# Rows transposed on VectorE from 128-byte runs, and both contexts from whole fp32 operands, in a four-layer graph network

### What is the reference?

```python
x = layernorm(x + L0(x, adj))        # masked attention, 12 heads of 32
x = layernorm(x + L1(x, adj))        # two convolutions, one after the other
x = layernorm(x + L2(x, adj, adj))   # attention with output projection
x = layernorm(x + L3(x, adj))        # one convolution

# a convolution of one graph, h is 128 x 384
u = h @ h.T / sqrt(384)
delta = softmax(u) * adj
attn = delta / (delta.sum(-1, keepdims=True) + 1e-10)
left, self_, right = h @ Wl.T + bl, h @ Ws.T + bs, h @ Wr.T + br
ctx = upper(attn) @ left + diag(attn)[:, None] * self_ + lower(attn) @ right
o = relu((ctx - mean(ctx)) / sqrt(var(ctx) + 1e-12) * gain + shift)
```

### What does the change do?

A pair's rows are now loaded by four DMAs, one for each group of 32 partitions, in runs of 32 features (128 bytes), so that partition 32b + r of `x_in` holds, for each of the three blocks of 128 features, features 32b to 32b + 31 of rows r, 32 + r, and so on. One VectorE transpose in blocks of 32 by 32 then gives `hT`, the rows with features on the partitions, for the whole pair; the six TensorE transposes are gone. ScalarE makes `xT_hi` from `hT` by one copy of the pair, and `xT_lo` is one subtraction on VectorE (in a convolution) or on GpSimd (in attention). `xT_hi` and `xT_lo` are doubled, and the rows are made ready during the step before, in attention two pairs ahead. In a convolution both contexts are now two products of whole fp32 operands, and the splitting of `dT` and of the sides is gone.

```diff
+    square_view = lambda a: a.rearrange("g q d -> (g q) d").rearrange("(j n i) (c b e) -> j b i c n e", i=SQ, n=G2 // SQ, c=C, e=SQ)
...
-        x_in = [sb(f"x_in{s}", [128, 2, D]) for s in range(2)]
+        x_in = [sb(f"x_in{s}", [128, C, G2 // SQ, SQ]) for s in range(2)]
...
-        xT_hi = sb("xT_hi", [128, C, G2], FP32R)
-        xT_lo = sb("xT_lo", [128, C, G2], FP32R)
+        xT_hi = [sb(f"xT_hi{s}", [128, C, G2], FP32R) for s in range(2)]
+        xT_lo = [sb(f"xT_lo{s}", [128, C, G2], FP32R) for s in range(2)]
...
-        def run_pairs(eng, step, unrolled=2):
...
+        def run_pairs(eng, step, unrolled=2, tail=2):
...
+        def rows_of(ph, j):
+
+            if isinstance(j, int) and j >= PAIRS:
+                return (PHASES[ph["p"] + 1], j - PAIRS) if ph["p"] + 1 < len(PHASES) else (None, None)
+            return ph, j
+
+        def previous_rows(ph, j, back):
+
+            if isinstance(j, int) and j < back:
+                return (PHASES[ph["p"] - 1], j - back + PAIRS) if ph["p"] else (None, None)
+            return ph, j - back
 
...
-                hold(sp, rows_transposed, 2 * (J - 1))
+                hold(sp, rows_transposed, J - 1)
                 if ph["p"] > 0:
                     for g in range(2):
                         sp.wait_ge(stored[g], 16 * (J - PAIRS + 1))
-                sp.dma_start(x_in[s][:, :, :], pair_view(ph["src"])[j]).then_inc(x_loaded[s], 16)
+                for b in range(128 // SQ):
+                    sp.dma_start(x_in[s][b * SQ:(b + 1) * SQ, :, :, :], square_view(ph["src"])[j, b]).then_inc(x_loaded[s], 16)
...
-                    if isinstance(i, int) and i >= PAIRS - 2:
-                        nph, nj = PHASES[ph["p"] + 1] if ph["p"] + 1 < len(PHASES) else None, i + 2 - PAIRS
-                    if nph:
+                    nph, nj = rows_of(ph, i + 2)
+                    if ph["kind"] == "attention":
+                        if not is_last(i):
+                            load_x(*rows_of(ph, i + 3), 1 - s)
+                    elif nph:
                         load_x(nph, nj, s)
...
-            def transpose_rows(ph, j, s, banks, frees, graphs=(0, 1)):
-
-                J = j + PAIRS * ph["p"]
-                pe.wait_ge(x_loaded[s], slot_count(J, s))
-                for g in graphs:
-                    for free, count in frees[g]:
-                        hold(pe, free, count)
-                    for c in range(C):
-                        last = nc.tensor.transpose(banks[g][:, c * 128:(c + 1) * 128],
-                                                   x_in[s][:, g, c * 128:(c + 1) * 128], ident[:, :])
-                    last.then_inc(rows_transposed, 1)
...
+                    if start and before:
+                        pe.wait_ge(dT_ready, 2 * PAIRS * (before["k"] + 1))
+                    q_free = [[(v_ready, 2 * J - 1)], [(v_ready, 2 * J)]]
+                    ahead = opening and main and ph["masked"]
+                    if opening:
+                        pe.wait_ge(xT_hi_ready, i + 2 + P0)
+                        pe.wait_ge(xT_lo_ready, i + 2 + P0)
+                    if ahead:
+                        opening_qk(o, 0, q_in_psum, q_free, start, (0,))
...
-                    n = 2 * I + g
-                    pe.wait_ge(hT_ready, n + 1)
+                def products_of_rows(i, I, g):
+                    n = 2 * I + g
+                    pe.wait_ge(rows_transposed, i + 1 + PAIRS * ph["p"])
                     hold(pe, dT_ready, n - 1)
                     for c in range(C):
...
-                    n = 2 * I + g
-                    pe.wait_ge(hT_hi_ready, n + 1)
-                    pe.wait_ge(hT_lo_ready, n + 1)
+                def project(i, I, s, g, first):
+                    xT = {"hi": xT_hi[s], "lo": xT_lo[s]}
+                    pe.wait_ge(xT_hi_ready, i + 1 + PAIRS * ph["p"])
+                    pe.wait_ge(xT_lo_ready, i + 1 + PAIRS * ph["p"])
                     frees = {("left", 0): (sides_ready, 4 * I), ("right", 0): (self_ready, 2 * I),
-                             ("self", 0): (hT_hi_ready, 2 * I + 1), ("left", 1): (hT_hi_ready, 2 * I + 2),
+                             ("self", 0): (self_ready, 2 * I - 1), ("left", 1): (sides_ready, 4 * I - 1),
                              ("right", 1): (sides_ready, 4 * I + 1), ("self", 1): (sides_ready, 4 * I + 2)}
...
-                    if g == 1:
-                        pe.wait_ge(dT_ready, n + 1)
-                        pe.wait_ge(sides_ready, 2 * n + 2)
-                        nc.tensor.matmul(dst, dT[g][:, 0, :], h_left[g], start=True, stop=False)
-                        nc.tensor.matmul(dst, dT[g][:, 1, :], h_right[g], start=False, stop=True).then_inc(ctx_in_psum, 1)
-                        return
-                    pe.wait_ge(dT_lo_ready, I + 1)
-                    pe.wait_ge(dT_hi_ready, I + 1)
-                    pe.wait_ge(sides_hi_ready, 2 * I + 2)
-                    pe.wait_ge(sides_lo_ready, 2 * I + 2)
-                    d, h_of = {"hi": dT_hi, "lo": dT_lo}, {"hi": side_hi, "lo": side_lo}
-                    steps = [(a, b, x) for x in range(2) for a, b in (("hi", "hi"), ("hi", "lo"), ("lo", "hi"))]
-                    for z, (a, b, x) in enumerate(steps):
-                        last = nc.tensor.matmul(dst, d[a][:, x, :], h_of[b][:, x, :], start=z == 0, stop=z == len(steps) - 1)
-                    last.then_inc(ctx_in_psum, 1)
+                    pe.wait_ge(dT_ready, n + 1)
+                    pe.wait_ge(sides_ready, 2 * n + 2)
+                    nc.tensor.matmul(dst, dT[g][:, 0, :], h_left[g], start=True, stop=False)
+                    nc.tensor.matmul(dst, dT[g][:, 1, :], h_right[g], start=False, stop=True).then_inc(ctx_in_psum, 1)
 
                 def step(i, s):
                     I, o = i + PAIRS * k, 1 - s
-                    products_of_rows(I, 0)
-                    products_of_rows(I, 1)
-                    project(I, 0, is_first(i))
+                    products_of_rows(i, I, 0)
+                    products_of_rows(i, I, 1)
+                    project(i, I, s, 0, is_first(i))
                     transpose_delta(I, 0)
                     transpose_delta(I, 1)
-                    project(I, 1, False)
+                    project(i, I, s, 1, False)
                     context(I, 0, is_first(i))
-                    if is_last(i):
-                        first_rows(ph["p"] + 1)
-                    else:
-                        transpose_rows(ph, i + 1, o, RING_BANKS[2:4],
-                                       [[(self_ready, 2 * I + 1)], [(sides_ready, 4 * I + 3)]])
                     context(I, 1, is_first(i))
...
+            def rows_high(ph, j, s):
+
+                if ph is None:
+                    return
+                act.wait_ge(rows_transposed, j + 1 + PAIRS * ph["p"])
+                user, at = previous_rows(ph, j, 2)
+                if user and user["kind"] == "attention":
+                    act.wait_ge(v_in_psum, 2 * (at + 1 + PAIRS * user["k"]))
+                elif user:
+                    act.wait_ge(proj_in_psum, 6 * (at + 1 + PAIRS * user["k"]))
+                nc.scalar.activation(xT_hi[s][:, :, :], hT[:, :, :], ACT.Copy).then_inc(xT_hi_ready, 1)
...
-                def opening_hT(J, g):
-                    n, P0 = 2 * J + g, 2 * PAIRS * (p - k)
-                    act.wait_ge(rows_transposed, n + 1 + P0)
-                    hold(act, u_in_psum, 2 * J)
-                    hold(act, hT_lo_ready, 2 * J)
-                    src = RING_BANKS[2 + g][:, 0:D].rearrange("p (c q) -> p c q", c=C)
-                    nc.scalar.activation(hT[:, :, g * N:(g + 1) * N], src, ACT.Copy).then_inc(hT_ready, 1)
-                    hold(act, proj_in_psum, 6 * J)
-                    nc.scalar.activation(xT_hi[:, :, g * N:(g + 1) * N], src, ACT.Copy).then_inc(hT_hi_ready, 1)
...
-                def side_high(I, x):
-                    act.wait_ge(sides_ready, 4 * I + x + 1)
-                    nc.scalar.activation(side_hi[:, x, :], (h_left[0], h_right[0])[x], ACT.Copy).then_inc(sides_hi_ready, 1)
-
-                def delta_high(I):
-                    act.wait_ge(dT_ready, 2 * I + 1)
-                    nc.scalar.activation(dT_hi[:, :, :], dT[0][:, :, :], ACT.Copy).then_inc(dT_hi_ready, 1)
...
-                        side_high(I, 0)
-                        side_high(I, 1)
+                        rows_high(*rows_of(ph, i + 1), 1 - s)
                         copy_self(I, 0)
                         if resid:
                             square_rows(cph, ci, 0)
-                        delta_high(I)
...
+            def transpose_rows(ph, j, s):
+
+                if ph is None:
+                    return
+                J = j + PAIRS * ph["p"]
+                dve.wait_ge(x_loaded[s], 4 * slot_count(J, s))
+                hold(dve, xT_lo_ready, J)
+                user, at = previous_rows(ph, j, 1)
+                if user and user["kind"] == "gcn":
```

(143 more changed lines are left out.)

31 lines of the change are left out of this document (removed).

### Where does the old version spend its time?

How to read it: one execution, slowest core, us unless ns; L and a number is a source line. 1 busy time by engine, 2 the same in 40 slices (tenths; PEclk the granted TensorE clock), 3 DMA queues, 4 the chain that set the end, 5 groups by cost and what they waited for, 6 DMA issues and landing times.

```text
span 2604.0 us, 73502 instructions
## 1 busy us (share of the span) xinstructions
PE 2556.7 (98%) x21504; PEld 2405.3 (92%) x21504; DVE 2227.8 (86%) x8860; ACT 1736.2 (67%) x6065; POOL 698.4 (27%) x1451
## 2 busy tenths in 40 slices
PE   8999999989999999999999999999999989999998
PEld 7998999979999999999999989999999979999998
DVE  6998888877887877988888889998888888888888
ACT  6888888884554444566565577877777765565655
POOL 0000000001111111333333334443344432333333
PEclk9999999999999999999999999999999999999999
DMA  4222222223222222432332232122212222323322
GB/s 136 66 80 81 74 68 81 78 70 106 65 63 71 64 62 65 136 101 86 96 100 83 88 101 80 61 61 64 78 61 61 66 69 86 101 87 95 100 84 76
DMA packets 178061, 211.72 MB, mean 81 GB/s; under 512 B 13808, under 2 KB 177904, under 8 KB 177904
## 3 DMA queue, kind: packets, MB, share of 16 engines
q1 hardware_dynamic: 177904, 210.16, 26.4%
HBM read 147.20 MB, written 62.91 MB: 81 GB/s over the span
## 4 chain that ended last, share of the span: by engine, by line
PE 96%; DVE 1%; issue 1%; POOL 1%; ACT 1%; DMA 0%; SPq 0%; POOLq 0%; DVEq 0%; ACTq 0%
PE bank L622 34%; PE bank L428 16%; PE bank L444 8%; PE bank L485 7%; PE bank L604 5%; PE bank L391 4%; PE bank L459 4%; PE bank L503 4%; PE bank L519 4%; PE bank L650 4%; PE bank L640 2%; PE bank L641 2%; PE bank L513 1%; PE bank L629 1%; ACT prob L769 0%
## 5 line engine op out<-in xcount | busy, mean ns | idle before, releaser
L769 ACT ACTIVATE prob<-score,neg_max 128x128 f32<-128x128 f32 x1536 | 596.7, 396 | 63.3 <-DVE neg_max L1045 61.9
L622 PE MATMUL bank<-w_hi,xT_hi 128*128 128x384 f32 x1728 | 600.1, 347 | 5.0 <-issue 5.0
L622 PE MATMUL bank<-w_hi,xT_lo 128*128 128x384 f32 x1728 | 583.7, 338 | 0.0
L622 PE MATMUL bank<-w_lo,xT_hi 128*128 128x384 f32 x1728 | 583.4, 338 | 0.0
L428 PE MATMUL bank<-xT_hi,w_hi 128*128 128x256 f32 x1152 | 334.6, 290 | 10.8 <-DVE w_lo L949 6.4
L622 PEld LDWEIGHTS bank<-w_hi,xT_hi 128*128 128x128 f32 x1728 | 325.9, 189 | 5.3 <-issue 5.3
L622 PEld LDWEIGHTS bank<-w_lo,xT_hi 128*128 128x128 f32 x1728 | 326.2, 189 | 0.0
L622 PEld LDWEIGHTS bank<-w_hi,xT_lo 128*128 128x128 f32 x1728 | 325.2, 188 | 0.0
L428 PE MATMUL bank<-xT_hi,w_lo 128*128 128x256 f32 x1152 | 324.7, 282 | 0.0
L428 PE MATMUL bank<-xT_lo,w_hi 128*128 128x256 f32 x1152 | 324.5, 282 | 0.0
L769 ACT ACTIVATION_READ_ACCUMULATOR prob<-score,neg_max 128x1 f32 x1536 | 298.4, 194 | 0.0
(11 more groups left out here) (128 smaller groups left out, 6600.0 us busy)
## 6 DMA issues: line engine op xcount, KB each, us to landing
between<-y_out SPq DMA_DIRECT2D x256, 192.0 KB, 1.9
x_in<-between SPq DMA_DIRECT2D x128, 384.0 KB, 3.9
x_res<-between SPq DMA_DIRECT2D x96, 384.0 KB, 3.4
adj_in<-in_adj SPq DMA_DIRECT2D x160, 128.0 KB, 3.1
x_in<-in_x SPq DMA_DIRECT2D x32, 384.0 KB, 4.2
x_res<-in_x SPq DMA_DIRECT2D x32, 384.0 KB, 3.4
out_dram<-y_out SPq DMA_DIRECT2D x64, 192.0 KB, 1.9
w_raw<-in_L_gnn_Wk SPq DMA_DIRECT2D x2, 576.0 KB, 6.3
```

Of the source, the lines that this page charges most:

```text
L622: last = nc.tensor.matmul(dst, xT[a][:, c, g * N:(g + 1) * N], w[b][:, weight, c, :], start=x == 0, stop=x == len(steps) - 1)
L769: last = nc.scalar.activation(prob[g][:, r, m, :], score[g][:, r, m, :], ACT.Exp, bias=neg_max[g][:, hd:hd + 1], scale=-1.0, accum_out=p_s ...
```

### How fast was the old version?

| what | value |
|---|---|
| median of 3 runs (2605.3 to 2605.36) | 2605.34 us |
| the profiled execution's own time | 2605.74 us |
| its span | 2604.0 us |
| TensorE matmul busy | 2556.7 us, 98% |
| VectorE busy | 2227.8 us, 86% |
| ScalarE busy | 1736.2 us, 67% |
| GpSimd busy | 698.4 us, 27% |
| share of TensorE in the chain that ended last | 96% |
| DMA, the share of 16 engines' span | 26.4%, 177904 packets, 210.16 MB |
| the six row transposes of a pair in the chain of all steps, line 391 | 4% |
| one convolution step, the sum of its pieces in the chain in order of time | 14.0 us |
| one 128x384 subtraction of VectorE, in `xT_lo` and `side_lo` | 558 and 552 ns |
| one 128x256 subtraction of VectorE, in `dT_lo` | 421 ns |

### What was predicted before the run?

TensorE was taken to set the time: from about 2605 us, 106 us of transposes come off, 25 return for contexts (net 81 less), and some 8 are added for start and waits, giving 2532 us, range 2508 to 2580.

### Did it help?

Run time went up by 2.6%.

The changed kernel takes 2672.2 us (median of 4 runs, 2671.16 to 2673.97) against 2605.32 us in the same comparison: a ratio of 1.0258, with a 95% interval of 1.024 to 1.0275. It is 67 us slower.

A forecast was written before the change was run, and what follows sets the result against it.

The forecast's parts named there:

- rows are now made ready a step ahead, so their chain has slack: All phases: rows prepared one step early were claimed to leave slack in the chain making them; no separate time given.
- what the change takes off TensorE should come off the end: All five phases: removing six transposes per pair, 0.66 us, saves 106 us; whole-operand contexts return 25; net 81 us less.
- The VectorE transpose of 128x768: VectorE, once per pair: estimated about 1 us, with VectorE staying below TensorE's load.
- The two whole contexts: Convolution step: the second graph's whole context was put at 0.65 + 0.65 = 1.30 us, against 1.04 for six split products.
- The 128-byte runs: Row loads: 192 packets per DMA engine at about 18 ns, about 3.5 us per pair against a 14.0 us convolution step.
- The strongest rival: Row loads: 62 ns packets make transfers 15.2 us, exceeding the 14.0 us convolution step; total near 2680 us; slower given 0.09.
- The allowance for new waits: Kernel start and attention: some 8 us added for a slower start and new short waits.

### Why was the prediction wrong?

The forecast was 2532 us (2508 to 2580), faster; measured were 2672.2 us, 67 us slower than before.

**The main cause.** In the unmasked attention the changed kernel waits for the next pair's transposed rows at the top of TensorE's step, ahead of three groups of products (the second graph's weighing of values, the next scores, the mixing of heads) that do not read them. The rows come out of a VectorE transpose, which is placed late in that engine's step, a ScalarE copy and a GpSimd subtraction. TensorE has run dry by then and waits 2.75 to 3.9 us in a step, 90.2 us in 28 steps. This stage went from 636.5 to 755.7 us. With those two waits alone put directly before the projection that reads the rows, the stage takes 636.4 us and the kernel 2553.1 us, 0.9805 of the kernel before (0.9789 to 0.9821). Filling the gap with useless products, the wait untouched, gave back 34 us and held the granted clock at 1.00, where it is 0.93 in the changed kernel: about 85 us of the loss is idle time, about 34 us a lower clock after it.

**The step that failed: "rows are now made ready a step ahead, so their chain has slack".** The prediction gave the chain that makes the rows no price beyond 8 us for a slower start and new short waits, and did not follow it to the place of the wait. In a convolution this holds: the products of the rows come at the top of the step, the transpose stands near the top of VectorE's step before, and TensorE stays busy 390.0 of 390 us. In the unmasked attention the transpose stands near the end of VectorE's step (at 1808.36 us, when TensorE's step ends at 1809.8), and it takes 0.94 us, the copy 0.85 and the subtraction 1.80. The masked attention has its two waits at the top as well and loses nothing by them, for there VectorE's transpose stands in the middle of its step: in one step it starts at 301.09 us, and GpSimd's subtraction ends at 306.68 us, 0.75 us before TensorE comes to the top of its next step. The diff shows the calls in the three engines' orders and the two waits at the top; in the kernel before, the projection itself waited, behind the mixing.

**The second step that failed: "what the change takes off TensorE should come off the end".** It did in the convolutions, by 52 us where 96 x (0.66 - 0.26) = 38 were forecast. It did not in either attention, where 64 x 0.66 = 42 us were forecast. TensorE was busy 397.6 of 400 us in the masked one, but without the six transposes it waits there for VectorE's row maxima and ScalarE's `qT` (0.27 and 0.32 us in one step). With the nine projection products that the change moved to the top of the step put back behind the scores, it waits 0.7 us for ScalarE's copies at the very place of the transposes. The stage takes 588.2 us after 587.1, or 585.4: the transposes filled time in which TensorE would have waited for another engine. In the unmasked attention with the two waits put before the projection, the stage takes 636.4 us after 636.5. In its later steps about half of the 0.66 us came off (19.6 us a step after 19.9), the rest became a wait for `attT_lo`; in earlier ones, where VectorE also prepares weights, the new transpose holds `attT_lo` back by more, and a step takes 20.5 us after 19.9 to 20.0. That the two cancel is chance. A share of 99% said that TensorE had no idle time, not that its work was what the step needed.

**What was right.** The VectorE transpose of 128x768 takes 0.97 us (forecast about 1). The two whole contexts take 1.30 us each. The 128-byte runs are cheap: the trace has 491520 packets of that size, which took 13.0 ns of a DMA engine each on average, where 18 were estimated, and VectorE's transpose waited for rows only once, 6.7 us at the start. The strongest rival, transfers slower than a convolution step, would have given nearly the measured time, 2680 us; the share of 32.9% and a stage that became shorter where the forecast had it grow show that it is not what happened.

**The allowance for new waits** was 8 us for the whole kernel; what came was 119 us in one stage and 42 us of gain that both attentions did not give. With the two waits put before the projection the kernel takes 2553.1 us, inside the forecast's range, and its whole gain is that of the convolutions.

### What carries over to other kernels?

When a piece of work moves from the engine that sets the time to a chain over others, follow that chain in each engine's own order to the instruction that ends it, and compare its end with the place of the wait, not with the place of the first use: TensorE stopped here for a wait at the top of a step although its next products needed nothing of it. Then look at what the removed work covered: an engine that is busy 99% of a step can still hide a wait for another engine, and what is taken out of it can turn into that wait. And a gap may cost more than itself: here a lower clock behind it added about 34 us to about 85.

### What did the runs show of the hardware?

In the step shown above the clock did not fall in the gap, but after TensorE had started again. Windows of that step of the changed kernel: the gap, the first products after it, the mixing, the projection; then the end of the gap in an earlier step, and the products behind the gap in the step after the one shown (window, its us, busy us and count of TensorE, its weight loads, VectorE, ScalarE and GpSimd, then granted clock, DMA share and GB/s).

```profile
1809.80:1812.50 2.70, 0.00 (x0) 0.00 (x0) 1.31 (x4) 0.39 (x1) 2.06 (x3) 1.00 0.40 96
1812.50:1814.50 2.00, 1.87 (x48) 1.38 (x48) 0.52 (x1) 0.49 (x1) 0.44 (x1) 0.88 0.90 267
1814.60:1817.30 2.70, 2.70 (x8) 2.70 (x9) 2.70 (x24) 1.97 (x11) 0.00 (x0) 0.50 0.73 114
1817.60:1821.60 4.00, 4.00 (x52) 3.85 (x50) 2.02 (x3) 3.04 (x16) 1.67 (x2) 1.00 0.08 30
...
1537.40:1538.50 1.10, 0.00 (x0) 0.00 (x0) 0.00 (x0) 0.00 (x0) 0.93 (x3) 0.56 0.57 135
...
1836.20:1841.20 5.00, 4.66 (x68) 4.28 (x69) 3.50 (x27) 2.77 (x13) 0.40 (x1) 1.00 0.82 184
```

The clock is at 1.00 through the gap, then at 0.50 (the level of 1.2 GHz) while the engine is busy 2.70 of 2.70 us, and at 1.00 again for the projection. Most steps of the stage pay this anew, but not all alike. Of its 28 waits for `xT_lo`, 15 had the clock fall after TensorE started again, 10 had it fall in the last part of the wait, as at 1537.4 us, and 3 had no low clock behind them, as at 1836.2 us. The Trainium skill, "TensorE: Matmul & The Clock Gate", section "What's actually happening", says that "the default state is throttled, and activity releases the throttle". The runs agree that activity holds the clock: with useless products in the gap the granted clock of the stage is 1.00, without them 0.93. That the lower level is the default one no run here shows.

GpSimd takes 1.82 us for the subtraction of two 128x768 fp32 operands that VectorE makes in 0.95 us. The Trainium skill, "GPSIMD Engine Reference", section "Key points", gives VectorE about twice the speed in elementwise work; the trace agrees, at 1.9.
